# Attention's bias rows: one transfer per pass of four visits into one of two halves, instead of one per visit

**Profile.** One profiled execution on the slowest core, in us unless ns is written; L12 is line 12 of the kernel. 1 busy time (PEld: TensorE's weight loads), 2 busy tenths in 40 slices (PEclk: granted clock), 3 DMA queues, 4 the chain that ended last, 5 costly groups with the idle time before them and its releaser, 6 DMA issues. The chain is left out here.

```text
span 2889.0 us, 67437 instructions
## 1 busy us (share of the span) xinstructions
PE 2167.5 (75%) x14142; PEld 1645.9 (57%) x14143; DVE 1905.9 (66%) x7116; ACT 665.2 (23%) x1204; POOL 1725.0 (60%) x1777
## 2 busy tenths in 40 slices
PE   0298989888898889886699856666666666666658
PEld 0255555555555555555699745555555555555547
DVE  7577777777777777774566555655565655555655
ACT  0333333333333333331100112222221222222210
POOL 0377777777777777760001146777767777777622
PEclk6599999999999999996699755566665655565558
DMA  1244554545454545552100023333333333333320
GB/s 43 68 125 137 139 142 129 142 129 142 129 143 129 142 130 141 139 127 75 32 1 2 15 63 77 82 83 83 84 78 84 84 82 81 84 83 83 78 46 12
DMA packets 433015, 264.84 MB, mean 92 GB/s; under 512 B 342821, under 2 KB 384660, under 8 KB 432948
## 3 DMA queue, kind: packets, MB, share of 16 engines
q0 software_dynamic: 68544, 171.40, 22.5%
q1 hardware_dynamic: 294418, 50.75, 9.2%
q10 hardware_dynamic: 69986, 41.88, 4.9%
HBM read 227.37 MB, written 15.97 MB: 84 GB/s over the span
## 5 line engine op out<-in xcount | busy, mean ns | idle before, releaser
L940 POOL DMA_INDIRECT edges_rows<-table,edges_idx x888 | 880.7, 992 | 302.0 <-issue 217.0
L2182 POOL DMA_INDIRECT all_arena<-table_kv,edges_idx x810 | 780.6, 964 | 301.3 <-issue 226.6
L1118 PE MATMUL edges_radial_ps<-edges_rows,edges_into_w 128*128 x1776 | 461.8, 396 | 101.6 <-SPq L957 75.3
L2394 PE MATMUL edges_acc<-edges_values,edges_into 128*128 128x136 f32 x1848 | 467.6, 417 | 11.7 <-DMA edges_values<-in_edge_attr 10.4
L1027 DVE TENSOR_SCALAR edges_cell<-first_ramp,first_strip_key,first_key 128x400 bf16<-128x400 f16 x1184 | 456.2, 385 | 0.0
L1118 PEld LDWEIGHTS edges_radial_ps<-edges_rows,edges_into_w 128*128 128x128 f32 x1776 | 319.3, 190 | 229.3 <-issue 188.9
L2394 PEld LDWEIGHTS edges_acc<-edges_values,edges_into 128*128 128x128 f32 x1848 | 387.0, 296 | 38.9 <-DVE edges_values L2286 20.1
L2364 PE MATMUL edges_t_ps<-all_ident,edges_into 128*128 128x128 bf16 x930 | 144.7, 287 | 344.6 <-DVE edges_into L2259 338.1
L1026 DVE TENSOR_SCALAR edges_low<-first_places,first_src_low 128x128 bf16<-128x128 bf16 x1184 | 339.4, 287 | 0.0
L2364 PEld LDWEIGHTS edges_t_ps<-all_ident,edges_into 128*128 128x128 bf16 x930 | 71.3, 120 | 383.5 <-DVE edges_into L2259 366.1
L1032 DVE TENSOR_SCALAR edges_into_w<-first_nodes,first_dst_f,first_weight 128x128 f32<-128x128 f32 x888 | 283.7, 373 | 0.0
(11 more groups left out here) (392 smaller groups left out, 2493.7 us busy)
## 6 DMA issues: line engine op xcount, KB each, us to landing
edges_values<-in_edge_attr SPq DMA_DIRECT2D x924, 32.0 KB
all_arena<-all_arena ACTq DMA_DIRECT2D x50, 400.0 KB
edges_rows<-table,edges_idx POOLq DMA_INDIRECT x888, 2.9
all_arena<-in_edge_attr ACTq DMA_DIRECT2D x51, 256.0 KB, 3.8
all_arena<-table_kv,edges_idx POOLq DMA_INDIRECT x810
edges_bias<-bias_kept SPq DMA_DIRECT2D x308, 12.0 KB
bias_kept<-edges_bias_out ACTq DMA_DIRECT2D x52, 64.0 KB
radial<-edges_radial_out ACTq DMA_DIRECT2D x25, 130.0 KB, 2.1
```

What stands on the lines that cost most here:

```text
L940: pool.indirect_dma_start(rows[:, n, :], None, table0, bass.IndirectOffsetOnAxis(ap=idx[:, n:n + 1], axis=0)).then_inc(s_rows[g], 16)
L1118: last = nc.tensor.matmul(radial_ps[:, 0:ROW0], into_w[:, h, j, :], rows[:, bass.ds(slot + h * G + j, 1), :].squeeze(1), start=False, stop ...
L2182: pool.indirect_dma_start(rows[:, n, :], None, table_kv, bass.IndirectOffsetOnAxis(ap=idx[:, n:n + 1], axis=0)).then_inc(s_rows[g], 16)
L2394: last = nc.tensor.matmul(acc[:, 0:2 * F + H2], into[:, g, j, :], values[:, h, j, :], start=False, stop=True, skip_group_check=True)
```

**Old kernel.**

| what | before |
|---|---|
| time, median of 3 runs | 2891.59 us (2887.0 to 2894.93) |
| profiled execution, its own time | 2890.82 us |
| its span in the profile | 2889.0 us |
| busy: PE, DVE, ACT, POOL | 2167.5, 1905.9, 665.2, 1725.0 us |
| gathers of attention (L2182, POOL) | 810, 780.6 us busy, 964 ns each |
| bias transfers (L2235, SyncE) | 308 of 12.0 KB |
| edge attribute transfers (L2240, SyncE) | 924 of 32.0 KB |

**Computes.**

```python
# 8 heads of 8; i = source, j = destination of each edge
Q, K, V = (x @ WQ + bQ), (x @ WK + bK), (x @ WV + bV)
h = silu(edge_attr_32 @ We1 + be1)
bias = h @ We2 + be2                                  # [edges, 8]
scores = sum(Q[j] * K[i], axis=-1) / sqrt(d_k) + bias
alpha = graph_softmax(scores, j, num_nodes)
attn_out = segment_sum(alpha[..., None] * V[i], j)    # attention
out = attn_out @ WO + bO
# fourth layer: segment_sum(x[src] + x[dst] + edge_attr_64, dst)
```

**Modification.** The four bias buffers, each filled per visit, become one tile of two halves of twelve columns. SyncE loads the twelve tiles of a pass in one transfer; it issues that of the next pass at the head of a pass, after it has seen the transfer of this pass land and the products of the pass before done (these read the half that is overwritten). One transfer goes out ahead of the loops, and one past the last pass is loaded and not read. VectorE takes its bias by an offset from a register, and one semaphore counts the transfers where there were four.

```diff
--- before.py
+++ after.py
@@ -2135,7 +2135,7 @@
                     starts = ph.sb("starts", [P, NW + 1])
                     idx = ph.sb("idx", [P, RUN * G], I32)
                     rows = Borrowed(nc, tag + "_ring", flat, near.at).sb("rows", [P, RUN * G, 2 * F])
-                    bias = ph.sb("bias", [P, 4, G, H2])
+                    bias = ph.sb("bias", [P, 2 * FRONT, H2])
                     into = ph.sb("into", [P, 4, G, P])
                     into_t = ph.sb("into_t", [P, 2, G, P], BF16)
                     prod = ph.sb("prod", [P, 2, G, H2 * (DK + 1)])
@@ -2153,7 +2153,7 @@
                     s_landed = ph.sem("s_landed")
                     s_rows = [ph.sem(f"s_rows{g}") for g in range(RUN)]
                     s_eas = [ph.sem(f"s_ea{h}") for h in range(2)]
-                    s_biases = [ph.sem(f"s_bias{g}") for g in range(4)]
+                    s_bias = ph.sem("s_bias_in")
                     SC = 2 if clamped else 1
                     halves_of = into[:, :, :, :].rearrange("p a j n -> p (a j n)").bitcast(BF16).rearrange(
                         "p (a j n t) -> p a j n t", a=4, j=G, t=2)
@@ -2216,29 +2216,46 @@
                             if clamped:
                                 sp.dma_start(src_i, src_kept).then_inc(s_ld, 16)
                                 sp.dma_start(dst_f[:, FRONT:FRONT + TT], dst_kept).then_inc(s_ld, 16)
+
+                            def load_bias(base, slot):
+
+                                first_row = in_range(sp.snap(base * P + (BATCH - FRONT * P)), 0, BATCH + (TT - FRONT) * P,
+                                                     "rows of a pass")
+                                with nc.allow_non_contiguous_dma("rows"):
+                                    sp.dma_start(bias[:, bass.ds(slot, FRONT), :],
+                                                 bias_kept[bass.ds(first_row, FRONT * P), :].rearrange("(t p) h -> p t h", p=P)
+                                                 ).then_inc(s_bias, 16)
+
+                            first_on, _ = first_columns(sp, 0)
+                            load_bias(first_on, 0)
                             with sp.Fori(0, NW) as w:
                                 cum, end = of_window(sp, w)
                                 first, _ = first_columns(sp, w)
+                                first_next, _ = first_columns(sp, w + 1)
                                 with sp.Fori(cum, end) as v:
+                                    base = in_range(sp.snap(first + FRONT * (v - cum)), 0, FRONT + G * (GROUPS - RUN), "columns")
+                                    going = is_less(sp, v + 1, end)
+                                    base_next = in_range(sp.snap(first_next + going * (base + FRONT - first_next)), 0,
+                                                         FRONT + G * (GROUPS - RUN), "columns")
+                                    slot_next = in_range(sp.snap(((v + 1) & 1) * FRONT), 0, FRONT, "two passes")
+                                    at_once(sp, base, base_next, slot_next)
+                                    sp.wait_ge(s_bias, 16 * (v + 1))
+                                    sp.wait_ge(s_prod, 4 * v + 4)
+                                    sp.sem_inc(s_ea, 1)
+                                    load_bias(base_next, slot_next)
                                     for g in range(4):
-                                        if g % 2 == 0:
-                                            base = in_range(sp.snap(first + FRONT * (v - cum) + g * G), 0, FRONT + G * (GROUPS - RUN + g), "columns")
-                                        h, column = g % 2, base + (g % 2) * G
+                                        h, column = g % 2, base + g * G
                                         firsts = [not_below(sp, least(sp, sp.snap((column + j) * P), E - P + FRONT * P), FRONT * P) - FRONT * P
                                                   for j in range(G)]
                                         at_once(sp, *firsts)
-                                        sp.wait_ge(s_prod, 4 * v + g + 1)
-                                        sp.sem_inc(s_ea, 1)
-                                        first_row = in_range(sp.snap(column * P + (BATCH - FRONT * P)), 0, BATCH + (TT - G) * P,
-                                                             "rows of three tiles")
-                                        with nc.allow_non_contiguous_dma("rows"):
-                                            sp.dma_start(bias[:, g], bias_kept[bass.ds(first_row, G * P), :].rearrange("(t p) h -> p t h", p=P)
-                                                         ).then_inc(s_biases[g], 16)
                                         sp.wait_ge(s_half, 4 * v + g + 3)
                                         sp.sem_inc(s_ea, 1)
                                         for j, e0 in enumerate(firsts):
                                             sp.dma_start(values[:, h, j, F + H2:2 * F + H2],
                                                          a["edge_attr_64"][bass.ds(in_range(e0, 0, E - P, "edges"), P), :]).then_inc(s_eas[h], 16)
+                            total, _ = of_window(sp, NW)
+                            sp.wait_ge(s_bias, 16 * (total + 1))
+                            sp.sem_inc(s_ea, 1)
 
                         @block.vector
                         def _(dve):
@@ -2260,7 +2277,7 @@
                                                              dst_f[:, bass.ds(base + (g % 2) * G + j, 1)], ALU.add, ALU.is_equal)
                                 last.then_inc(s_into, 1)
 
-                            def scores(slot, gathered, tile_next, v, g):
+                            def scores(slot, gathered, tile_next, held, v, g):
 
                                 h, k = g % 2, 4 * v + g
                                 mine = rows[:, bass.ds(slot, G), 0:F]
@@ -2270,8 +2287,8 @@
                                 dve.wait_ge(s_q, k + 3)
                                 dve.tensor_tensor(nine[:, :, :, 0:DK], mine.rearrange("p j (h d) -> p j h d", d=DK),
                                                   q_ps[:, h, 0:G * F].rearrange("p (j h d) -> p j h d", d=DK, h=H2), ALU.mult)
-                                dve.wait_ge(s_biases[g], 16 * (v + 1))
-                                dve.tensor_tensor(nine[:, :, :, DK], bias[:, g], lift[:, :].unsqueeze(1).broadcast_to([P, G, H2]),
+                                dve.wait_ge(s_bias, 16 * (v + 1))
+                                dve.tensor_tensor(nine[:, :, :, DK], bias[:, bass.ds(held + g * G, G), :], lift[:, :].unsqueeze(1).broadcast_to([P, G, H2]),
                                                   ALU.add).then_inc(s_prod, 1)
                                 dve.wait_ge(s_prod, k + 5)
                                 dve.tensor_reduce(score[:, h].rearrange("p (j h) -> p j h", h=H2), nine, AX, ALU.add).then_inc(s_score, 1)
@@ -2308,11 +2325,12 @@
                                     w_next = in_range(dve.snap(w + 1 - going), 0, NW, "one past the last at most")
                                     base_next = in_range(dve.snap(first_next + going * (base + FRONT - first_next)), 0, FRONT + G * (GROUPS - RUN), "columns")
                                     tile_next = in_range(dve.snap(tile_new + going * (base - tile_new)), 0, G * (GROUPS - RUN), "tiles")
-                                    at_once(dve, base, w_next, base_next, tile_next)
+                                    held = in_range(dve.snap((v & 1) * FRONT), 0, FRONT, "two passes")
+                                    at_once(dve, base, w_next, base_next, tile_next, held)
                                     for g in range(4):
                                         gathered = not_below(dve, dve.snap(ahead_of + 4 * done + g), kept_one)
                                         slot = in_range(dve.snap((gathered & (RUN - 1)) * G), 0, (RUN - 1) * G, "four slots")
-                                        scores(slot, gathered, tile_next, v, g)
+                                        scores(slot, gathered, tile_next, held, v, g)
                                         if g < 2:
                                             match(w, base + 2 * G, v, g + 2)
                                         else:
```

**Estimate beforehand.** GpSimd's gathers were taken to bound attention: 810 at about 1.24 us, some 1,007 of 1,080 us. About 9 us off the starting 2891.59 us gave 2,882 us, 8 times in 10 between 2,861 and 2,899.

**After the run.** About level: a run takes 0.19% more time than it did.

The changed kernel takes 2892.3 us (median of 20 runs, 2887.62 to 2897.77) where the kernel before, in 20 runs, takes 2886.78 us (2883.77 to 2894.93): a ratio of 1.0019, 95% interval 1.0012 to 1.0026. It is slower by some 5.5 us. The 2891.59 us that the forecast started from was the median of three runs and lay 4.8 us high, so the ratios compare better than the times: 2,882 us was 0.9967 of that start.

A forecast was written before the change was run, and what follows sets the result against it.

The forecast's parts named there:

- a gain of 9: Attention: a quarter to a third of GpSimd's 34 us above the issue gap goes, about 9 us; faster by over 0.3%: 0.47.
- the bias wait was mostly slack: VectorE in attention: without its 96.0 us in 126 bias waits it would come sooner to a wait for GpSimd.
- a quarter to a third of GpSimd's wait would go: GpSimd's 43.3 us in 31 waits for VectorE's weighting, some 34 us above the issue gap: about 9 us saved.
- SyncE's 2.99 us per visit: Pace where kept groups are revisited across window boundaries: 0.38 us for the bias, 1.37 for three edge loads, rest mostly arithmetic.
- the burst of rows: Head of each pass: four times the descriptors delay edge loads or gathers, 0.3 us in 77 passes, 23 us; slower: 0.16 overall.
- SyncE would be relieved by some 1.5 us per pass: SyncE in attention: three bias issues of four and their arithmetic go, an estimated 1.5 us per pass.
- the first edge load of a pass come later: SyncE at the head of each pass: wait and descriptors delay it, mostly within a visit's three gathers or 3.7 us.

**Why the prediction was wrong.**

**The cause.** GpSimd's gathers set the pace of attention. Hiding the bias transfer can win some 5 us there, and the change gives that back twice: once in arithmetic on VectorE for the register offset into the two halves, once in the transfers of a pass at a time. Ratios to the kernel before, by what was left in (the kernels without transfers or without the offset read the first pass's bias for nearly all edges):

| VectorE's register offset | transfers | ratio | 95% interval | GpSimd held by VectorE, 1700 to 2750 us |
|---|---|---|---|---|
| no | four per pass (the kernel before) | 1 | | 43.3 us in 31 waits |
| yes | four per pass | 1.0012 | 1.0003 to 1.0021 | 53.0 us in 36 |
| no | none | 0.9982 | 0.9973 to 0.9991 | 36.1 us in 14 |
| yes | none | 1.0007 | 0.9998 to 1.0016 | 41.5 us in 22 |
| no | one per pass | 1.0001 | 0.9992 to 1.0010 | 37.7 us in 17 |
| yes | one per pass (the change) | 1.0019 | 1.0012 to 1.0026 | 43.4 us in 23 |

In the order in which the change adds them up, that is 5.2 us won (0.9982), 5.5 us lost by the transfers (0.9982 to 1.0001) and 5.2 us lost by the offset (1.0001 to 1.0019), each uncertain by some 3 us: -5.2 + 5.5 + 5.2 = +5.5 us, where the prediction had a gain of 9. The waits in the last column hold an ordinary gap of 0.32 us each (222.6 us in 696 gaps put down to "issue" before), which GpSimd would have had anyway. Without it they come to 33.4, 41.5, 31.6, 34.5, 32.3 and 36.0 us, in the order of the rows. In each of the three pairs the wait is longer with the offset than without it, by 8.1, 2.9 and 3.7 us. These are single profiles; the ratios carry the argument.

**That the bias wait was mostly slack: right.** The prediction said that VectorE, freed of 96.0 us of waits for the bias, would come sooner to a wait for GpSimd. The wait is gone, and VectorE's idle time at the copy behind the gathers grew from 309.9 to 409.3 us. The Trainium skill, "Perfetto Trace Analysis", section "Optimization Strategy", says to look for the gaps of the engine one is optimizing for and for what blocks it there; the traces agree: 96.0 us of another engine's waits went, and GpSimd's gathers with their gaps took 1083.9 us instead of 1081.9.

**That a quarter to a third of GpSimd's wait would go, about 9 us: the place was right, the size too large.** The prediction took the 43.3 us that GpSimd waited for VectorE, 34 us of them above the ordinary gaps, as what could shrink. With no bias transfers and fixed addresses the kernel took 0.9982 of before: 0.0018 x 2886.62 = 5.2 us, with an interval from 2.6 to 7.8 us. This still includes the saving of all transfers, so that hiding them can't be shown to win more. The place is where the prediction put it: at a window boundary, groups that were kept are weighted a second time before GpSimd may gather again. Of GpSimd's waits for VectorE before the change, all those over 0.45 us end within 3 to 11 us of a window's first copy on VectorE. The four longest, where two groups are kept, add up to 33.0 us before, 29.2 us in the changed kernel and 28.6 us with neither transfers nor offset. What sets the pace there was read wrongly, as the next step shows.

**The step that failed: the sum had one term, the gain, and none for VectorE's program or for the rows.** The prediction took the pace at the window boundaries to be SyncE's 2.99 us per visit and the waits for the bias. It counted what SyncE does more and less, and put VectorE's new register offset at nothing without a word. But at the head of each of the 25 windows VectorE idles for 4.79 to 4.92 us in the kernel before, and that is no wait: VectorE's own scalar program runs there, loads of words and register arithmetic, in front of the first copy of the window. The kernel before, some of the instructions on VectorE's queue between 2696 and 2703.5 us, one window head (duration min/median/max in ns), then the gap that they help to fill, and the gap at the same window head with the register offset alone:

```profile
L288 DVEq FUSED_REGOPS  x7: 57/190/230, 2698.4 to 2700.7; - x7
L288 DVEq TENSOR_LOAD <-all_runs x4: 298/302/317, 2698.0 to 2700.2; - x4
```

```profile
2702.86 0.17 DVE L2269 COPY edges_idx<-all_arena  x1 [4.89 <-issue]
```

```profile
2708.18 0.17 DVE L2269 COPY edges_idx<-all_arena  x1 [5.01 <-issue]
```

The window head is just where GpSimd is held for kept groups to be weighted again. The offset adds a group of register operations to every visit, at the bias addition. The bias addition's line, 1685 to 2800 us, before and then with the register offset alone:

```profile
L2274 DVE TENSOR_TENSOR edges_prod<-edges_bias,attention_lift x308: 194/201/264, 1701.8 to 2777.8; 128x24 f32<-128x24 f32 x154
```

```profile
L2274 DVEq FUSED_REGOPS  x308: 57/75/75, 1703.1 to 2783.5; - x154
L2274 DVE TENSOR_TENSOR edges_prod<-edges_bias,attention_lift x308: 193/201/271, 1703.2 to 2783.6; 128x24 f32<-128x24 f32 x154
```

With what the offset changes at other lines, VectorE's queue runs 3,393 such groups in attention instead of 3,085, and 310.2 us of them instead of 279.5 us. Most of that is hidden: a visit in full flow did not get longer (2.15 us with and without it). At the window heads it shows. The mean gap there is 4.88 to 4.93 us in the three kernels of the table without the offset and 5.00 to 5.03 us in the three with it. 25 x 0.11 = 2.8 us, for the offset alone, is of the size of the measured 0.0012 x 2886.62 = 3.5 us, whose interval reaches from 0.9 to 6.1 us; that the whole cost goes by this way is likely, not shown. The same offset costs 7.2 us (3.5 to 10.9) where there are no transfers and 5.2 us (1.9 to 8.5) with one per pass, and the larger bias tile is not the cause, since the kernels without the offset have it too. The Trainium skill, "Perfetto Trace Analysis", section "Sequencer Loop", has control instructions run by the sequencer itself instead of being queued for the engine; the traces agree, with window heads at which word loads and register operations run for some 4.9 us and VectorE does nothing.

**That the burst of rows would cost nothing in the sum: it costs about what hiding the wait brings.** The prediction named the burst only as the way to the slower side, 0.3 us in each of 77 passes or 23 us. With fixed addresses, one transfer per pass took 1.0001 where no transfers took 0.9982, which is 5.5 us (1.8 to 9.2); with the offset, 1.0019 where none took 1.0007, 3.5 us (0.2 to 6.8). So the cost is there, but some 0.05 to 0.07 us per pass and not 0.3. The profiles put 0.7 and 1.5 us of it on GpSimd's wait for VectorE, ordinary gaps left out. Longer gathers are not shown: they were busy for 780.5 to 782.6 us and 782.1 to 783.1 us in these pairs, but the profiles of all kernels with one or four transfers per pass spread from 779.4 to 784.3 us. Moving the transfer within the pass changed nothing: issued behind the second visit's edge loads the kernel took 1.0016 of before. With the rows loaded three times, TensorE waited 275 us for its edge attributes and the kernel took 1.0158. The Trainium skill, "Perfetto Trace Analysis", section "DMA Optimizations", recommends to batch small transfers into larger ones, and calls this primary where HBM utilization is high and the kernel bound by its DMA; here no run shows a gain from that. The rows stayed 32 bytes each (342,821 packets under 512 B before, 340,678 after).

**That SyncE would be relieved by some 1.5 us per pass: about right, and worth nothing that a run shows.** SyncE's waits between 1700 and 2750 us grew from 72.5 to 169.7 us, 1.3 us per pass. The prediction had the first edge load of a pass come later, mostly without harm. TensorE's wait for edge loads did grow from 9.6 to 67.6 us; with the transfer moved behind the second visit it fell to 50.2 us and the time stayed. SyncE was not far from its end, though. Loading the same data a pass ahead in four transfers, with one more wait per visit than the kernel before, left SyncE 0.5 us of waits and made a pass 15.1 us where the kernel before used 14.1 us, and the kernel took 1.0291 of before.

What stays open is the way by which the transfers cost their 3.5 to 5.5 us: through the gathers, the edge loads or neither.

**What to carry to other kernels.**

Before a wait is hidden, ask which engine sets the pace and whether that engine waits for the one that is freed; here 96 us of waits were worth some 5. An engine's idle time is no room for scalar work where the idle time is itself scalar work: a gap of the same length at every loop head, released by "issue" or by an event that came earlier, can be the engine's own program, and register operations added to it can land on the path. Test a part of the change alone on the kernel before, since two costs and a gain of the same size look like "nothing happened".

**What the runs showed of the hardware.**

- Issuing one transfer takes SyncE nearly the same whether it has 384 or 1,536 rows of 32 bytes: 383 ns and 399 ns (medians of the issue instruction before and after). With three of 1,536 rows right behind each other that no longer holds: the first took 404 ns, the second and third a median of 706 ns and up to 2312 ns.
- The delay behind such rows is far from proportional: TensorE waits for edge attributes between 1700 and 2750 us for 35.5 us with no bias transfers, 67.6 us with one of 1,536 rows at the head of each pass and 275.2 us with three. GpSimd's wait for VectorE in these kernels is 41.5, 43.4 and 79.9 us.
- Loading a word from SBUF into a register takes VectorE 0.30 us, four times per window head. The Trainium skill, "DMA: Bandwidth & Descriptors", section "Latency and other measured facts", gives a floor of about 600 ns for it; the measured 298 to 317 ns decide here.
